# The layer-norm chains of an eight-core transformer block stack: two of four tiles scaled on ScalarE, sums by halves, fewer filler products

## The chip, the cores and the metric

The kernel runs on the 8 cores of one Trainium2 chip. Each core has its own batch element of x (512 tokens of 128 features, four tiles of 128x128) and does all four blocks on it; the cores exchange nothing, and each also computes one small global maximum over all eight batch elements for itself. The metric is the device time of the slowest core, in microseconds. The engines are TensorE (PE; its weight loads are PEld), VectorE (DVE), ScalarE (ACT), GpSimd (POOL) and SyncE (SP), which issues the DMAs.

## What is computed

```python
x = x + attn_a(layernorm(x))   # random-feature attention, 16 heads of 64, then an ELU feed-forward, two norms inside
x = x + ffn(layernorm(x))      # ffn(x): h = layernorm(x)*g+b; 16-head softmax attention; x + ctx@Wo;
                               #   m = layernorm(x)*g+b; 8 experts gelu(m@W1[e]+b1[e])@W2[e]+b2[e],
                               #   top 2 of 8 by softmax(m@Wg) weigh them; x + attention + experts
x = x + attn_b(layernorm(x))   # causal rotary attention, 16 heads of 8
x = x + ffn(layernorm(x))      # the same block and weights as the second line
# layernorm(x) = (x - mean) / sqrt(var + eps), over the 128 features of a token
# end of attn_a: out1 = ln(x + attention)*g1+b1 ; return ln(out1 + elu(out1@W1+b1)@W2+b2)*g2+b2
```

## The kernel before

The program is a chain of stages, each a `Block` with a stream of work for each engine, and a barrier of all engines behind it. The order on each engine is the order in which it is written; semaphores (`wait_ge`, `then_inc`) join the engines. There is no scheduler.

1. **The performer** (`performer_body`) is `attn_a`. At its end stands a serial tail: `out_ps` (attention products, 64 matmuls of 128x128 into bank 0), the sum with y into `r1`, the norm `q_norm1`, four transposes (L933), ScalarE's eviction (L735), the up products (L938), ELU, the down products (L943), the sum into `f2`, the norm `q_norm2`, gain and rest (L633, L636).
2. For each layer L0, L1, L2 a **front** (`attention_front`): the norm of x (names `L0f_`, `L1f_`, `L2f_`), four transposes of z (L1140), q and k products (L1146), then the parts of q and k are split, stacked and sent. L1 is the rotary layer. L0 and L2 norm twice, once for z and once for the value y that is added later; both powers come out of one GpSimd instruction of 8 columns (L1067).
3. `attention_main`, the softmax attention. No line of it is touched.
4. For L0 and L2 the **experts** (`L0e_`, `L2e_`): output projection, the norm of the sum in PSUM, four transposes (L1590), then for each expert 8 up products (L1620, 8 instructions) and 16 down products (L1629, 32 instructions), with the sum of expert e on VectorE (L1750) while TensorE does expert e+1. The last sum goes to x; in L2 one DMA stores it.

Every norm is one chain: VectorE takes statistics of four tiles (L115), writes one element of a tile that nothing reads (`gate`, L120), joins the statistics (L122), adds eps (L130); GpSimd raises to the power -0.5 (L108); VectorE subtracts the mean and scales, tile by tile (L138); TensorE transposes. Beside five of these chains TensorE runs `keep_busy` (L73): products of constants that no one reads, 24 at the program's start (left alone), then 30, 26 in each front, 28 in each expert block. They stand ahead of the transposes in TensorE's order.

## Time and profile before

| what | value |
|---|---|
| time, median of 2 runs | 568.81 us (562.83 and 574.78) |
| the profiled execution: its time | 541.07 us |
| its span on the slowest core (core 1) | 539.3 us |
| spans of the eight cores | 535.4 to 539.3 us |
| PE busy | 476.1 us (88%), 2672 matmuls |
| PE weight loads busy | 265.1 us (49%) |
| DVE busy | 289.4 us (54%) |
| ACT busy | 206.8 us (38%) |
| POOL busy | 52.4 us (10%) |
| fillers, L73, 188 of them | 26.6 us busy |

Busy shares are averages over stages with different limits. In the attention and expert stages TensorE is busy nearly all of the time. Between them stand the serial chains, in which the engines wait for each other in turn; those are what this change edits, and they are read from the timeline.

### The profile page before, as it was taken

How to read it: one execution, taken by the hardware profiler on the slowest of the kernel's cores; microseconds unless marked ns; L12 is line 12 of the kernel's file. 1: busy time of each engine (PE TensorE's matmuls, PEld its weight loads, DVE VectorE, ACT ScalarE, POOL GpSimd, SP SyncE). 2: the span in 40 equal slices, each digit the busy share in tenths (PEclk: the TensorE clock that was granted, in tenths of full speed). 3: DMA queues.
4: the chain of work that ended last, by engine and by line, in shares of the span. 5: the costliest groups of instructions: out<-in, count | busy, mean ns of one | idle time of the engine just before them, and what ended most of it. 6: DMA issues, size and time to landing. Idle time of an engine off the chain costs nothing. (4 is left out here: it accounts for less than half of the span.)

```text
span 539.3 us, 7139 instructions; the slowest of 8 cores (535.4 to 539.3 us)
## 1 busy us (share of the span) xinstructions
PE 476.1 (88%) x2672; PEld 265.1 (49%) x2672; DVE 289.4 (54%) x703; ACT 206.8 (38%) x282; POOL 52.4 (10%) x160
## 2 busy tenths in 40 slices
PE   6999899997975699989999968899768999899996
PEld 4554466542843223325777734444433332466775
DVE  3797775845455898704211265865169984232111
ACT  2334333113020356653444214256331668253331
POOL 2100000620021011100000000111011110000000
PEclk8999999998987879999999995899997999899999
DMA  6769000000000630000000006300035100000000
GB/s 167 193 147 259 15 1 1 2 1 0 1 0 1 219 89 2 2 0 1 2 0 2 0 30 194 90 3 3 0 105 162 47 2 2 1 0 1 0 1 19
DMA packets 27367, 23.84 MB, mean 44 GB/s; under 512 B 4222, under 2 KB 24518, under 8 KB 27334
## 3 DMA queue, kind: packets, MB, share of 16 engines
q1 hardware_dynamic: 27334, 23.40, 15.7%
q8 instruction: 21, 0.34, 0.3%
q14 instruction: 12, 0.10, 0.1%
HBM read 15.81 MB, written 7.34 MB: 43 GB/s over the span
## 5 line engine op out<-in xcount | busy, mean ns | idle before, releaser
L1307 DVE TENSOR_REDUCE L_row_max<-ps 128x1 f32<-128x512 f32 (+2 forms) x192 | 108.6, 615 | 18.6 <-PE ps L1380 10.2
L1344 ACT ACTIVATE L_probs_t<-ps 128x1024 f32<-128x1024 f32 (+1 forms) x96 | 85.3, 917 | 64.8 <-PE ps L1407 40.6
L1377 PE MATMUL ps<-k_stack,q_stack 128*128 128x512 bf16 (+2 forms) x192 | 69.4, 400 | 7.9 <-DVE L_row_max L1307 3.6
L1407 PE MATMUL ps<-q_stack,k_stack 128*128 128x512 bf16 (+1 forms) x192 | 53.8, 367 | 0.5 <-ACT L_probs_t L1344 0.5
L768 PE MATMUL ps<-q_stack 128*128 128x512 f32 x112 | 52.8, 599 | 0.0
L512 DVE TENSOR_REDUCE m_tile_max<-ps 128x1 f32<-128x1024 f32 x32 | 38.9, 1220 | 20.4 <-PE ps L768 20.2
L1377 PEld LDWEIGHTS ps<-k_stack,q_stack 128*128 128x128 bf16 x192 | 19.6, 103 | 53.9 <-DVE L_row_max L1307 25.5
L1423 PE MATMUL ps<-L_probs_t,v_stack 128*32 128x512 f32 (+3 forms) x384 | 46.0, 551 | 0.0
L73 PE MATMUL ps<-ones,identb 128*128 128x256 bf16 x188 | 26.6, 309 | 14.6 <-PEq L61 11.4
L1629 PEld LDWEIGHTS ps<-ffn_w,L2e_ht 128*128 128x128 f32 x256 | 29.7, 192 | 3.3 <-issue 3.3
L1629 PEld LDWEIGHTS ps<-ffn_w,L0e_ht 128*128 128x128 f32 x256 | 29.7, 192 | 3.3 <-issue 3.3
L1669 ACT ACTIVATE L0e_ht<-ps,ffn_b 128x512 f32<-128x512 f32 x32 | 21.6, 687 | 25.2 <-PE ps L1620 24.5
L1669 ACT ACTIVATE L2e_ht<-ps,ffn_b 128x512 f32<-128x512 f32 x32 | 21.6, 687 | 24.8 <-PE ps L1620 24.1
L73 PEld LDWEIGHTS ps<-ones,identb 128*128 128x128 bf16 x188 | 20.6, 111 | 19.7 <-issue 15.0
L768 PEld LDWEIGHTS ps<-q_stack 128*128 128x128 f32 x112 | 20.0, 190 | 20.8 <-issue 20.5
L1629 PE MATMUL ps<-ffn_w,L0e_ht 128*128 128x128 f32 x256 | 29.7, 275 | 0.0
L1629 PE MATMUL ps<-ffn_w,L2e_ht 128*128 128x128 f32 x256 | 29.7, 275 | 0.0
L1620 PE MATMUL ps<-L0e_xt,ffn_w 128*128 128x512 f32 x64 | 29.0, 597 | 0.7 <-DVE L0e_xt L1730 0.7
L1620 PE MATMUL ps<-L2e_xt,ffn_w 128*128 128x512 f32 x64 | 29.0, 596 | 0.7 <-DVE L2e_xt L1730 0.7
L1407 PEld LDWEIGHTS ps<-q_stack,k_stack 128*128 128x128 bf16 x192 | 16.5, 100 | 26.2 <-ACT L_probs_t L1344 10.7
L1750 DVE SCALAR_TENSOR_TENSOR L2e_acc<-ps,L2e_gate,L2e_acc 128x128 f32<-128x128 f32 x28 | 7.9, 344 | 34.8 <-PE ps L1629 34.7
L1750 DVE SCALAR_TENSOR_TENSOR L0e_acc<-ps,L0e_gate,L0e_acc 128x128 f32<-128x128 f32 x28 | 7.9, 344 | 34.8 <-PE ps L1629 34.7
(334 smaller groups left out, 586.1 us busy)
## 6 DMA issues: line engine op xcount, KB each, us to landing
L_q_parts<-L_front_parts SPq DMA_DIRECT2D x9, 384.0 KB, 3.9
L_k_parts<-L_front_parts SPq DMA_DIRECT2D x9, 384.0 KB, 4.2
q_stack<-L_q_parts SPq DMA_DIRECT2D x9, 288.0 KB
k_stack<-L_k_parts SPq DMA_DIRECT2D x9, 288.0 KB
x_every<-in_L_attn_a_x SPq DMA_DIRECT2D x8, 256.0 KB, 7.1
ffn_w<-in_L_ffn_W SPq DMA_DIRECT2D x1, 2048.0 KB
q_stack<-in_L_attn_a_Wk SPq DMA_DIRECT2D x1, 512.0 KB, 5.2
a_wq<-in_L_attn_a_Wq SPq DMA_DIRECT2D x1, 512.0 KB, 6.8
```

The lines of the kernel that those rows point to most:

```text
L73: nc.tensor.matmul(ps[:, bank, 0:2 * P], c["identb"][:], c["ones"][:].bitcast(BF16), start=True, stop=True)
L512: v.tensor_reduce(tmax[:, n:n + 1], flat2(features(n)), AX.X, ALU.max).then_inc(max_done, 1)
L768: last = nc.tensor.matmul(banks[:, half, :], cols, weights[:, half * 512:(half + 1) * 512], start=True, stop=True)
L1307: nc.vector.reduce_max(mx[:, s % 2, (h % 2) * QT + i:(h % 2) * QT + i + 1], ps[:, bank("scores", g, u), 0:keys(i)], AX.X).then_inc(use_don ...
L1344: nc.scalar.activation(pt[:, pt_slot(t, u), :, q0:SEQ], ps[:, 2 + 2 * (u % 2):4 + 2 * (u % 2), q0:SEQ], ACT.Exp, scale=scale).then_inc(exp ...
L1377: last = nc.tensor.matmul(ps[:, to, 0:keys(i)], qs[:, g, h, i * P:(i + 1) * P], ks[:, g, h, 0:keys(i)], start=True, stop=not causal)
L1407: last = nc.tensor.matmul(ps[:, pair, q0:SEQ], ks[:, t, h, kt * P:(kt + 1) * P], qs[:, t, h, q0:SEQ], start=True, stop=not causal)
L1423: last = nc.tensor.matmul(ps[32 * h:32 * h + 32, OUT_BANK, q0:SEQ], vs[:, t, kt, h, :], pt[:, pt_slot(t, QT * (h // 2) + kt), h % 2, q0:SE ...
L1620: nc.tensor.matmul(ps[:, UP_BANKS[f], :], w["w1"][:, e, f * P:(f + 1) * P], xt[:, par, :], start=True, stop=True).then_inc(up_ps, 1)
L1629: last = nc.tensor.matmul(ps[:, 4 + e % 2, i * P:(i + 1) * P], ht[:, e % 2, f, i * P:(i + 1) * P], w["w2"][:, e * FC + f, :], start=f == 0 ...
L1669: nc.scalar.activation(ht[:, e % 2, f, :], ps[:, UP_BANKS[f], :], ACT.Gelu_apprx_tanh, bias=w["b1"][:, e * FC + f:e * FC + f + 1]).then_in ...
L1750: last = v.scalar_tensor_tensor(dst, ps[:, 4 + e % 2, i * P:(i + 1) * P], gate[:, par, i, e:e + 1], acc[:, par, i, :], ALU.mult, ALU.add)
```

## The change

- **No gate.** The copy into `gate` is gone from every norm (15 of them).
- **Two of four tiles on ScalarE.** In `q_norm1`, the three fronts and the two expert blocks, VectorE subtracts the mean of tiles 2 and 3 (`centre`) before the power is waited for; when the power is there, VectorE scales tiles 0 and 1 as before and ScalarE multiplies tiles 2 and 3 in place (`activation` Copy with a scale from SBUF).
- **z's power first.** In L0 and L2 the 8-column power becomes two of 4 columns, that of z first. All four tiles of y are scaled after the second half of ht.
- **Sums by halves in two banks.** In the performer's tail the attention and down products of tiles 2 and 3 go to a second bank; the sum and the statistics of tiles 0 and 1 are taken first. The last four chunks of the attention products are done for tiles 0 and 1, and then for tiles 2 and 3. The last expert's tiles 2 and 3 go to another bank, and its sum starts at half; the final store is two DMAs.
- **The last norm is folded.** `q_norm2` has no product of its own: (f - mean) * gain in one instruction per tile ahead of the power, then times the power plus the rest.
- **Fewer fillers.** 30 to 24, 26 to 19 (three fronts), 28 to 20 (two expert blocks).

VectorE's order at the end of the performer (`q_` names are of its two norms, `x_every` holds r1, kept, f2 and x), before, from the down products on:

```order
L628 TENSOR_TENSOR x_every<-x_every,ps 128x512
L115 BN_STATS q_norm_stats<-x_every 128x6 x4
L120 COPY q_norm_gate<-minus_half 1x1
L122 BN_AGGR q_norm_mv<-q_norm_stats 128x2 x4
L130 TENSOR_SCALAR q_norm_var<-q_norm_mv 128x4
L138 TENSOR_SCALAR x_every<-x_every,q_norm_mv,q_norm_rstd 128x128 x4
L633 TENSOR_TENSOR x_every<-x_every,a_ln_g 128x512
L636 TENSOR_TENSOR x_every<-x_every 128x512
```

The same place now:

```order
L672 TENSOR_TENSOR x_every<-x_every,ps 128x256
L114 BN_STATS q_norm_stats<-x_every 128x6 x2
L672 TENSOR_TENSOR x_every<-x_every,ps 128x256
L114 BN_STATS q_norm_stats<-x_every 128x6 x2
L130 BN_AGGR q_norm_mv<-q_norm_stats 128x2 x4
L160 TENSOR_SCALAR q_norm_var<-q_norm_mv 128x4
L678 SCALAR_TENSOR_TENSOR x_every<-x_every,q_norm_mv,a_ln_g 128x128 x4
L684 SCALAR_TENSOR_TENSOR x_every<-x_every,q_norm_rstd 128x128 x4
```

The subtraction has moved ahead of the power, together with the gain (L678), and only L684 is left behind it.

VectorE's order in the front of layer 2, before:

```order
L115 BN_STATS L2f_norm_x_stats<-x_every 128x6 x4
L120 COPY L2f_norm_x_gate<-minus_half 1x1
L122 BN_AGGR L2f_norm_x_mv<-L2f_norm_x_stats 128x2 x4
L1093 TENSOR_SCALAR L2f_variances<-L2f_norm_x_mv 128x4
L1094 TENSOR_SCALAR L2f_variances<-L2f_norm_x_mv 128x4
L1097 TENSOR_SCALAR L_front_z<-x_every,L2f_norm_x_mv,L2f_two_rstd 128x128 x4
L1099 TENSOR_SCALAR y_all<-x_every,L2f_norm_x_mv,L2f_two_rstd 128x128
L1101 TENSOR_SCALAR L_front_ht<-ps,ffn_ln_g,ffn_ln_b 128x256
```

The same place now:

```order
L114 BN_STATS L2f_norm_x_stats<-x_every 128x6 x4
L130 BN_AGGR L2f_norm_x_mv<-L2f_norm_x_stats 128x2 x4
L1164 TENSOR_SCALAR L2f_variances<-L2f_norm_x_mv 128x4
L1165 TENSOR_SCALAR L2f_variances<-L2f_norm_x_mv 128x4
L139 TENSOR_SCALAR L_front_z<-x_every,L2f_norm_x_mv 128x128 x2
L1169 TENSOR_SCALAR L_front_z<-x_every,L2f_norm_x_mv,L2f_two_rstd 128x128 x2
L1172 TENSOR_SCALAR L_front_ht<-ps,ffn_ln_g,ffn_ln_b 128x256
L1176 TENSOR_SCALAR y_all<-x_every,L2f_norm_x_mv,L2f_two_rstd 128x128 x4
```

Two subtractions (L139) stand where VectorE had nothing to do but wait for GpSimd, and the first tile of y has moved behind ht.

```diff
 
+def statistics(norm, src, first, count):
+
+    for i in range(first, first + count):
+        last = norm.nc.vector.bn_stats(norm.stats[:, i, :], src[i])
+    if first + count == QT:
+        last.then_inc(norm.stats_done, 1)
+
+
...
+
+def join(norm, dve, k):
+
     nc = norm.nc
-    for i in range(QT):
-        last = nc.vector.bn_stats(norm.stats[:, i, :], src[i])
-    last.then_inc(norm.stats_done, 1)
-
-
     dve.wait_ge(norm.stats_done, k + 1)
-    nc.vector.tensor_copy(norm.gate[:, :], norm.half[0:1, 0:1])
     for i in range(QT):
         last = nc.vector.bn_aggr(norm.mv[:, i, :], norm.stats[:, i, :])
     last.then_inc(norm.aggr_done, 1)
     dve.wait_ge(norm.aggr_done, k + 1)
 
 
+def centre(norm, dve, tiles, src, dst):
+
+
+    for i in tiles:
+        last = norm.nc.vector.tensor_scalar(dst[i], src[i], norm.mv[:, i, 0:1], None, ALU.subtract)
+    last.then_inc(norm.centred, 1)
+
+
+def scale_centred(norm, act, tiles, dst, each):
+
+    act.wait_ge(norm.centred, 1)
+    act.wait_ge(norm.rstd_done, 1)
+    for i in tiles:
+        norm.nc.scalar.activation(dst[i], dst[i], ACT.Copy, scale=norm.rstd[:, i:i + 1]).then_inc(each, 1)
+
+
 def take_statistics(norm, dve, k, src):
 
...
     norm.nc.vector.tensor_scalar(norm.var[:, :], norm.mv[:, :, 1], norm.eps, None, ALU.add).then_inc(norm.var_done, 1)
 
 
-def normalise(norm, dve, k, src, dst, each=None):
+def normalise(norm, dve, k, src, dst, each=None, tiles=range(QT)):
 
     dve.wait_ge(norm.rstd_done, k + 1)
     dve.wait_ge(norm.var_done, k + 1)
-    for i in range(QT):
+    for i in tiles:
         last = norm.nc.vector.tensor_scalar(dst[i], src[i], norm.mv[:, i, 0:1], norm.rstd[:, i:i + 1],
                                             ALU.subtract, ALU.mult)
         if each is not None:
...
+    OUT_HALVES, DOWN_HALVES = (0, 2), (6, 0)
+
+    def halves(banks, half):
+        return ps[:, banks[half], 2 * half * P:(2 * half + 2) * P].rearrange("p (i e) -> p i e", i=2)
 
     with nc.Block() as block:
...
             first = [r1[:, i, :] for i in range(QT)]
-            dve.wait_ge(out_ps, 1)
-            v.tensor_tensor(r1[:], y_all, ps[:, 0, :].rearrange("p (i e) -> p i e", i=QT), ALU.add).then_inc(r1_ready, 1)
-            dve.wait_ge(r1_ready, 1)
-            take_statistics(norm1, dve, 0, first)
-            normalise(norm1, dve, 0, first, first).then_inc(n1_ready, 1)
+            for half in range(2):
+                two = slice(2 * half, 2 * half + 2)
+                dve.wait_ge(out_ps, half + 1)
+                v.tensor_tensor(r1[:, two, :], y_all[:, two, :], halves(OUT_HALVES, half), ALU.add).then_inc(r1_ready, 1)
+                dve.wait_ge(r1_ready, half + 1)
+                statistics(norm1, first, 2 * half, 2)
+            combine(norm1, dve, 0)
+            centre(norm1, dve, (2, 3), first, first)
...
             dve.wait_ge(kept_ready, 1)
-            v.tensor_tensor(f2[:], kept[:], ps[:, 6, :].rearrange("p (i e) -> p i e", i=QT), ALU.add).then_inc(f_ready, 1)
-            dve.wait_ge(f_ready, 1)
-            take_statistics(norm2, dve, 0, second)
-            normalise(norm2, dve, 0, second, second).then_inc(n2_ready, 1)
-            dve.wait_ge(n2_ready, 1)
-            v.tensor_tensor(f2[:], f2[:], wide_row("ln2_g"), ALU.mult).then_inc(g2_ready, 1)
-            dve.wait_ge(g2_ready, 1)
+            for half in range(2):
+                two = slice(2 * half, 2 * half + 2)
+                dve.wait_ge(down_ps, half + 1)
+                v.tensor_tensor(f2[:, two, :], kept[:, two, :], halves(DOWN_HALVES, half), ALU.add).then_inc(f_ready, 1)
+                dve.wait_ge(f_ready, half + 1)
+                statistics(norm2, second, 2 * half, 2)
+            combine(norm2, dve, 0)
+
+            for i in range(QT):
+                last = v.scalar_tensor_tensor(second[i], second[i], norm2.mv[:, i, 0:1], w["ln2_g"][:], ALU.subtract, ALU.mult)
+            last.then_inc(weighted, 1)
+            dve.wait_ge(weighted, 1)
+            dve.wait_ge(norm2.rstd_done, 1)
             dve.wait_ge(xb_ready, 1)
-            v.tensor_tensor(x_res, xb[:], f2[:], ALU.add)
+            for i in range(QT):
+                v.scalar_tensor_tensor(x_res[:, i, :], second[i], norm2.rstd[:, i:i + 1], xb[:, i, :], ALU.mult, ALU.add)
 
...
             rows_after = c["qs"][64:P, :, :, :].rearrange("p g h t -> p (g h t)").bitcast(F32)
             s_.activation(rows_after, c["ones"][64:P, 0:1].to_broadcast([64, GROUPS * GH * SEQ // 2]), ACT.Copy, scale=0.0)
+            scale_centred(norm1, act, (2, 3), [r1[:, i, :] for i in range(QT)], n1_scaled)
...
             for j in range(CH - 1):
                 spread_out(j)
-            for j in range(CH):
+            def chunk_products(j, half):
+                for i in (2 * half, 2 * half + 1):
+                    last = nc.tensor.matmul(ps[:, OUT_HALVES[half], i * P:(i + 1) * P], qf[:, i, j, :], pv[:, j, :],
+                                            start=i == 2 * half and j == 0, stop=j == CH - 1, skip_group_check=True)
+                if j == CH - 1:
+                    last.then_inc(out_ps, 1)
+
+
+            for j in range(4):
                 pe.wait_ge(scaled, j + 1)
                 if j == 0:
                     pe.wait_ge(pv_ready, 1)
                 if j == 3:
                     spread_out(CH - 1)
-                for i in range(QT):
-                    last = nc.tensor.matmul(ps[:, 0, i * P:(i + 1) * P], qf[:, i, j, :], pv[:, j, :],
-                                            start=i == 0 and j == 0, stop=j == CH - 1, skip_group_check=True)
-            last.then_inc(out_ps, 1)
-            keep_busy(nc, c, ps, 7, 30)
-            pe.wait_ge(n1_ready, 1)
+                chunk_products(j, 0)
+                if j == 1:
+                    chunk_products(0, 1)
+                if j > 0:
+                    chunk_products(j, 1)
+            for half in range(2):
+                for j in range(4, CH):
+                    pe.wait_ge(scaled, j + 1)
+                    chunk_products(j, half)
+            keep_busy(nc, c, ps, 7, 24)
             for i in range(QT):
+                if i == 0:
+                    pe.wait_ge(n1_ready, 1)
+                if i >= 2:
+                    pe.wait_ge(n1_scaled, i - 1)
                 last = nc.tensor.transpose(ps[:, 5, i * P:(i + 1) * P], r1[:, i, :], c["ident"][:])
...
-            last.then_inc(down_ps, 1)
+                    last = nc.tensor.matmul(ps[:, DOWN_HALVES[i // 2], i * P:(i + 1) * P], ht[:, c_, i * P:(i + 1) * P],
+                                            w["w2"][:, c_, :], start=i % 2 == 0 and c_ == 0, stop=c_ == FC - 1,
+                                            skip_group_check=True)
+                    if c_ == FC - 1 and i % 2 == 1:
+                        last.then_inc(down_ps, 1)
 
...
-            nc.gpsimd.tensor_tensor(twice[:].rearrange("p a i -> p (a i)"), pre[:].rearrange("p a i -> p (a i)"),
-                                    c["half"][:], ALU.pow).then_inc(twice_ready, 1)
+            for which in (1, 0):
+                nc.gpsimd.tensor_tensor(twice[:, which, :], pre[:, which, :], c["half"][:, 0:QT],
+                                        ALU.pow).then_inc(twice_ready, 1)
 
...
             v.tensor_scalar(pre[:, 0, :], norm_x.mv[:, :, 1], 1e-5, None, ALU.add)
             v.tensor_scalar(pre[:, 1, :], norm_x.mv[:, :, 1], 1.0 + 1e-5, 1e-10, ALU.mult, ALU.add).then_inc(pre_ready, 1)
+            centre(norm_x, dve, (2, 3), xs, zs)
             dve.wait_ge(twice_ready, 1)
-            for i in range(QT):
+            for i in range(2):
                 v.tensor_scalar(zs[i], xs[i], norm_x.mv[:, i, 0:1], twice[:, 1, i:i + 1],
                                 ALU.subtract, ALU.mult).then_inc(z_ready, 1)
-            v.tensor_scalar(ys[0], xs[0], norm_x.mv[:, 0, 0:1], twice[:, 0, 0:1], ALU.subtract, ALU.mult)
             dve.wait_ge(zt_ps, 2)
             v.tensor_scalar(ht[:, 2 * P:SEQ], ps[:, 6, 2 * P:SEQ], w["ln1_g"][:, 0:1], w["ln1_b"][:, 0:1],
                             ALU.mult, ALU.add).then_inc(ht_kept, 1)
-            for i in range(1, QT):
+            dve.wait_ge(twice_ready, 2)
+            for i in range(QT):
                 v.tensor_scalar(ys[i], xs[i], norm_x.mv[:, i, 0:1], twice[:, 0, i:i + 1], ALU.subtract, ALU.mult)
...
         s = nc.scalar
+        act.wait_ge(norm_x.centred, 1)
+        if rope:
+            act.wait_ge(norm_x.rstd_done, 1)
+        else:
+            act.wait_ge(twice_ready, 1)
+        for i in (2, 3):
+            power = norm_x.rstd[:, i:i + 1] if rope else twice[:, 1, i:i + 1]
+            s.activation(z[:, i, :], z[:, i, :], ACT.Copy, scale=power).then_inc(z_scaled, 1)
         act.wait_ge(zt_ps, 1)
         if rope:
             s.copy(ht[:, 0:2 * P], ps[:, 0, 0:2 * P]).then_inc(ht_ready, 1)
...
     @block.tensor
     def _(pe):
-        keep_busy(nc, c, ps, 7, 26)
+        keep_busy(nc, c, ps, 7, 19)
         for i in range(QT):
-            pe.wait_ge(z_ready, i + 1)
+            pe.wait_ge(z_ready if i < 2 else z_scaled, i % 2 + 1)
...
 
+    def down_bank(e, i):
+
+        return UP_BANKS[0] if e == EXPERTS - 1 and i >= 2 else 4 + e % 2
+
...
                 output_products(nc, pe, c, w, a, ps, ctx_all, ct, ct_ps, ct_ready, ct_kept, o_ps)
             if slot == 3:
-                keep_busy(nc, c, ps, UP_BANKS[3], 28)
+                keep_busy(nc, c, ps, UP_BANKS[3], 20)
                 for i in range(QT):
-                    pe.wait_ge(z_ready, i + 1)
...
                 for f in range(FC):
-                    last = nc.tensor.matmul(ps[:, 4 + e % 2, i * P:(i + 1) * P], ht[:, e % 2, f, i * P:(i + 1) * P],
+                    last = nc.tensor.matmul(ps[:, down_bank(e, i), i * P:(i + 1) * P], ht[:, e % 2, f, i * P:(i + 1) * P],
                                             w["w2"][:, e * FC + f, :], start=f == 0, stop=f == FC - 1)
+                if e == EXPERTS - 1 and i == 1:
+                    last.then_inc(last_half, 1)
             last.then_inc(down_ps, 1)
 
...
 
-            dve.wait_ge(down_ps, n + 2)
+            if e == EXPERTS - 1:
+                dve.wait_ge(last_half, 1)
+            else:
+                dve.wait_ge(down_ps, n + 2)
             if e == 0:
                 dve.wait_ge(acc_ready, b + 1)
                 dve.wait_ge(gate_ready, b + 1)
             else:
                 dve.wait_ge(added, n + 2)
             for i in range(QT):
+                if e == EXPERTS - 1 and i == 2:
+                    dve.wait_ge(down_ps, n + 2)
                 dst = acc[:, par, i, :] if e < EXPERTS - 1 else tile_of(x_res, b * QT + i)
-                last = v.scalar_tensor_tensor(dst, ps[:, 4 + e % 2, i * P:(i + 1) * P], gate[:, par, i, e:e + 1],
+                last = v.scalar_tensor_tensor(dst, ps[:, down_bank(e, i), i * P:(i + 1) * P], gate[:, par, i, e:e + 1],
                                               acc[:, par, i, :], ALU.mult, ALU.add)
-            last.then_inc(added, 1)
+                if e == EXPERTS - 1 and i % 2 == 1:
+                    last.then_inc(summed, 1)
+            if e < EXPERTS - 1:
+                last.then_inc(added, 1)
...
         def _(sp):
-            for b in range(BATCHES):
-                sp.wait_ge(added, b * EXPERTS + (EXPERTS + 2))
-                sp.dma_start(out_v[:, bass.ds(b, 1), :, :].rearrange("p a i e -> p (a i) e"),
-                             tiles_of(x_res, b)).then_inc(stored, 16)
-
-            sp.wait_ge(stored, 16 * BATCHES)
+            for half in range(2):
+                sp.wait_ge(summed, half + 1)
+                sp.dma_start(out_v[:, 0, 2 * half:2 * half + 2, :], x_res[:, 2 * half:2 * half + 2, :]).then_inc(stored, 16)
+
```

## Rows read from the trace of the kernel before

**Rows 1.** Spans and granted clock of the cores, the slowest one.
```profile
core 1: 539.3 us, clock 0.943
```

**Rows 2.** Timeline of core 1, q_norm1: start us, us, engine, line, operation [idle before].
```profile
139.96 4.73 PE L927 MATMUL ps<-m_query_exponents,a_query_features 128*128 128x128 f32 x40
...
146.35 0.14 DVE L120 COPY q_norm_gate<-minus_half 1x1 f32<-1x1 f32 x1
...
147.06 1.02 POOL L108 TENSOR_TENSOR q_norm_rstd<-q_norm_var,minus_half 128x4 f32<-128x4 f32 x1 [35.18 <-DVE q_norm_var L130]
...
149.28 0.66 PE L933 MATMUL ps<-ident,x_every 128*128 128x128 f32 x4 [1.32 <-DVE x_every L138]
...
150.96 5.24 PE L938 MATMUL ps<-x_every,a_w 128*128 128x512 f32 x8 [1.02 <-ACT x_every L735]
```

**Rows 3.** Timeline of core 1, q_norm2.
```profile
159.94 0.69 DVE L628 TENSOR_TENSOR x_every<-x_every,ps 128x512 f32<-128x512 f32 x1 [1.25 <-PE ps L943]
...
162.28 1.02 POOL L108 TENSOR_TENSOR q_norm_rstd<-q_norm_var,minus_half 128x4 f32<-128x4 f32 x1 [9.03 <-DVE q_norm_var L130]
...
165.21 0.69 DVE L636 TENSOR_TENSOR x_every<-x_every 128x512 f32<-128x512 f32 x1
```

**Rows 4.** Timeline of core 1, front of layer 0.
```profile
167.23 4.91 PE L73 MATMUL ps<-ones,identb 128*128 128x256 bf16 x26 [7.33 <-PEq L61]
...
168.92 1.64 POOL L1067 TENSOR_TENSOR L0f_two_rstd<-L0f_variances,minus_half 128x8 f32<-128x8 f32 x1 [5.62 <-DVE L0f_variances L1094]
...
171.98 0.60 PE L1140 MATMUL ps<-ident,L_front_z 128*128 128x128 f32 x4
```

**Rows 5.** Timeline of core 1, experts of layer 0.
```profile
244.41 3.22 PE L73 MATMUL ps<-ones,identb 128*128 128x256 bf16 x28
...
246.25 1.01 POOL L108 TENSOR_TENSOR L0e_norm_rstd<-L0e_norm_var,minus_half 128x4 f32<-128x4 f32 x1 [18.72 <-DVE L0e_norm_var L130]
...
247.76 1.28 PE L1590 MATMUL ps<-ident,L0e_z 128*128 128x128 f32 x4
```

**Rows 6.** Timeline of core 1, front of layer 1.
```profile
313.37 1.01 POOL L108 TENSOR_TENSOR L1f_norm_x_rstd<-L1f_norm_x_var,minus_half 128x4 f32<-128x4 f32 x1 [66.12 <-DVE L1f_norm_x_var L130]
314.42 1.11 DVE L138 TENSOR_SCALAR L_front_z<-x_every,L1f_norm_x_mv,L1f_norm_x_rstd 128x128 f32<-128x128 f32 x4 [1.12 <-POOL L1f_norm_x_rstd L108]
314.82 1.10 PE L1140 MATMUL ps<-ident,L_front_z 128*128 128x128 f32 x4
```

**Rows 7.** The chain that ended last, core 1, front of layer 2: start us, us, what.
```profile
393.58 1.65 POOL L2f_two_rstd L1067
...
395.65 1.11 PE ps L1140 x4
```

**Rows 8.** Timeline of core 1, experts of layer 2.
```profile
469.45 4.25 PE L73 MATMUL ps<-ones,identb 128*128 128x256 bf16 x28
...
471.33 1.01 POOL L108 TENSOR_TENSOR L2e_norm_rstd<-L2e_norm_var,minus_half 128x4 f32<-128x4 f32 x1 [19.39 <-DVE L2e_norm_var L130]
...
473.54 0.60 PE L1590 MATMUL ps<-ident,L2e_z 128*128 128x128 f32 x4
```

**Rows 9.** Timeline of core 1, the last sum and the store.
```profile
534.54 1.13 DVE L1750 SCALAR_TENSOR_TENSOR x_every<-ps,L2e_gate,L2e_acc 128x128 f32<-128x128 f32 x4 [2.44 <-PE ps L1629]
535.69 0.41 SPq L1767 DMA_DIRECT2D out_x<-x_every  x1
```

**Rows 10.** Timeline of core 1, a GpSimd fill beside a norm's tiles.
```profile
102.01 3.51 POOL L459 MEMSET k_stack<- 64x4096 f32 x1
...
104.34 2.44 DVE L138 TENSOR_SCALAR q_stack<-x_every,m_norm_mv,m_norm_rstd 128x128 f32<-128x128 f32 x4
```

**Rows 11.** Timeline of core 1: ScalarE's eviction of 256 columns with scale and bias.
```profile
396.27 0.56 ACT L1122 ACTIVATE L_front_ht<-ps,ffn_ln_b,ffn_ln_g 128x256 f32<-128x256 f32 x1 [7.35 <-PE ps L1140]
```

**Rows 12.** Timeline of core 0: the up products of the performer.
```profile
147.72 3.67 PE L938 MATMUL ps<-x_every,a_w 128*128 128x512 f32 x8 [1.02 <-ACT x_every L735]
```

**Rows 13.** Windows of core 1: stretch, us, busy time of each engine, granted clock (PEclk), DMA.
```profile
152.00:153.00 1.00, 1.00 (x3) 0.48 (x2) 0.00 (x0) 0.00 (x0) 1.00 (x1) 0.50 0.00 0
```

35 lines of the change are left out of this document (26 added, 9 removed).

## The prediction

> **What bounds the kernel now.** I read the spans of the cores first: all eight lie between 535.4 and 539.3 us, so no core waits for another and the slowest, core 1 [rows 1], stands for all. The page has TensorE busy 88% of the span; the attention and expert stages, some 500 us of it, are not touched but for the last sum. Next the chain of waits: it runs through TensorE's products and, between them, through a piece in which each engine waits for the one before it, as statistics, GpSimd's power, VectorE's tiles, transposes [rows 7]. Then the timeline of each norm that the change edits: the performer's two [rows 2, 3], three fronts [rows 4, 6, 7], two expert blocks [rows 5, 8]. In each I measure against X, the end of GpSimd's power, when the last transpose ends. What is saved there is saved from the end, since the stage behind waits for it; seven places of 0.5 to 1.5 us can't be more than some 8 us of 541.
>
> The profiled execution took 541.07 us (span 539.3), the two timed ones 562.83 and 574.78, median 568.81: the timed ones lie 22 to 34 us above the profiled one, for the same program. The sum below is made on the profiled one and taken off the median. About 2% (11.4 us) is what a measurement of this kernel can tell from no change.
>
> **Edits with one answer.** The gate copy takes 0.14 us at most [rows 2]; I take 0.07 at each place of a serial chain. Of the eight norms at the start only the first (0.07) is ahead of all else; the other seven are beside TensorE's products. Fillers write a bank that nothing reads; taking some away costs nothing unless the clock answers (below). GpSimd's product chain with kept waits for two more tiles and still ends microseconds ahead of its use. The later y tiles in the fronts wait for the second power and stand behind ht, where VectorE waits for ScalarE anyway: nothing.
>
> **Sums by halves.** q_norm1: the products end at 144.69 (139.96 + 4.73) and the gate starts at 146.35 [rows 2], so sum and statistics take 1.66. The sum of 512 columns takes 0.69 [rows 3], the statistics the other 0.94 or so. Of the second half, 256 columns are 0.35 to 0.69, taken 0.45, and two statistics 0.5: 0.98 instead of 1.66. The first half needs 0.95 us and the second half's last four chunks, 16 instructions at 0.118 (4.73 / 40), give it 1.9: covered. With the gate, **0.75**. q_norm2: only the last four instructions (0.47) lie between the halves, so the first half's work is mostly uncovered. 0 to 0.47, taken 0.23, with the gate **0.3**. Last sums: four tiles take 1.13 [rows 9], two take 0.6, so 0.53 each in layers 0 and 2 (the instruction has the same form): **1.06**. The store: from its issue at 535.69 to the span's end are 3.6 us [rows 1, 9] of issue, transfer and wait; halving the bytes behind the last sum saves 0 to 1.8, and a fixed part surely is most of it: **0.4**.
>
> **z's power first.** The 8-column power takes 1.64 [rows 4], the 4-column one 1.01 [rows 5]: 0.63 in the two fronts that have it.
>
> **Two tiles on ScalarE.** Before, in layer 1's front, X is 314.38, the four tiles end at 315.53 and the transposes at 315.92 [rows 6], X + 1.54, 0.39 behind the last tile. An ACTIVATE of 128 columns from SBUF with a scale is not in the trace; 256 columns with scale and bias take 0.56 [rows 11], so 0.28 to 0.56 each, taken 0.42, two in 0.84. VectorE's two take 0.6. The last tile is then there at X + 0.88 and the transposes end at X + 1.27, if the subtraction is done by X.
>
> The Trainium skill ("ScalarE: Activation LUTs", What ACT_TABLE_LOAD costs) gives 186 ns + 0.833 ns per column, 93 ns more for a pointer operand and as much overlap; by an estimate from it two tiles take 0.68 us and the sum would be some 0.7 us larger over five places. No row here shows this form.
>
> **Is it done by X?** The two subtractions start right behind the variance, and GpSimd's power starts about when the second one does. Both read and write SBUF. The one stretch of the trace where such tiles meet a long GpSimd instruction: the fill from 102.01 ends at 105.52; tiles that begin at 104.34 take 2.44 us for four instead of 1.11 [rows 6, 10], and the extra 1.33 is the rest of the fill (1.18) and a little more. So these tiles stood until GpSimd was done. I take it that a power holds them as well: the second subtraction runs only after X (0.34 later), and the power is held 0.1 by the first. Against it: a fill writes all the time, a power of four columns hardly touches memory, and no row shows a power beside such tiles. The bounds are thus 0 and this.
>
> The Trainium skill ("SBUF — State Buffer", Who interferes with whom) speaks against the change here: VectorE and GpSimd share a port pair, whoever issues first holds it for the whole instruction and the other stands; `tensor_scalar` in its two-port mode takes it, and an instruction with two SBUF inputs meets a GpSimd instruction that reads. By that rule the trace agrees with the fill, and the case held below is the one it gives; ScalarE never waits, and tiles read from PSUM don't either.
>
> Place by place, gain held / free:
> - q_norm1: before, transposes end at 149.94 = X + 1.86 [rows 2]. Free: VectorE's two at X + 0.64, four transposes of 0.66, X + 1.33: 0.53. Held: last tile at X + 1.22, end X + 1.63, less 0.1: 0.13.
> - q_norm2: before, X is 163.30 and the end 165.90 [rows 3], 2.60. Free: four fused instructions (1.13 by [rows 9]) lie under the power, four more behind it: 1.16, gain 1.44. Held: three of the first four run after X (0.86), end X + 2.05, less 0.1: 0.45. This is the largest term and the one that the question moves most.
> - Front of layer 0: TensorE is the bound. 26 fillers take 4.91, 0.189 each, and the transposes end at 172.58 though the power ended at 170.56 [rows 4]. 19 fillers end at 170.82; tiles are there by 170.74 (free) or 171.18 (held). The transposes take 0.6, or 1.2 at that pace: end 171.4 to 172.0. **0.8** in both.
> - Experts of layer 0: X + 1.78 [rows 5] becomes X + 1.27, the source is PSUM: 0.51 + 0.07. **0.58** in both.
> - Front of layer 1: free 0.27 + 0.07 = 0.34. Held: end X + 1.61, less 0.1, plus 0.07: -0.10.
> - Front of layer 2: X + 1.53 [rows 7], power 0.63, gate 0.07. Free 0.96, held 0.52.
> - Experts of layer 2: 28 fillers took 4.25 and held the transposes, which ended at 474.14; the power had ended at 472.34 [rows 8]. 20 end by 472.5, so now the tiles bound it: 472.27 + 1.27 = 473.54. **0.60** in both.
>
> Sum held: 0.07 + 0.75 + 0.13 + 0.3 + 0.45 + 0.8 + 0.58 - 0.10 + 0.52 + 0.60 + 1.06 + 0.4 = **5.6 us**. Sum free: 0.07 + 0.75 + 0.53 + 0.3 + 1.44 + 0.8 + 0.58 + 0.34 + 0.96 + 0.60 + 1.06 + 0.4 = **7.8 us**.
>
> **Forecast, chance 0.42: held.** 568.81 - 5.6 = **563.2 us** (535.5 in an execution like the profiled one), 1% faster.
>
> **Rival 1, 0.33: free.** GpSimd's power leaves VectorE alone. 568.81 - 7.8 = 561.0 (533.3), 1.4% faster. For it: what the power does is arithmetic, not traffic. Against it: the fill.
>
> **Rival 2, 0.12: the clock falls, slower.** With fewer fillers TensorE idles longer ahead of the transposes: some 0.9 us in layer 0's experts, where the fillers now end at 246.7 and the first tile comes at 247.6, against 0.13 before [rows 5]. On core 1 the up products of the performer came after idle stretches of 1.32 and 1.02 us and took 5.24 us [rows 2], at a granted clock of 0.50 (the 1.2 GHz level) in their middle [rows 13]; on core 0 the same eight took 3.67 [rows 12]. That is 1.57 more per place, and 0.6 for transposes at that level: 2.2. At all six places of fewer fillers 13.2, less 5.6: 568.81 + 7.6 = 576.4. From three places on it eats the whole gain. Against it: core 0 had the same 1.02 us of idleness ahead of those products and did them at the quick pace [rows 12]; and in q_norm1 the idle stretches get shorter, not longer, because the tiles come earlier by more than the fillers lost. In layer 0's front the clock is low for all of the fillers already; the risk is that it rises later.
>
> **Rival 3, 0.13: more than the sum, or another spread.** Core 1 gets back its 1.57 at the up products because the idle stretch ahead of them is shorter. 7.8 + 1.57 = 9.4: 559.4. In this case too belongs that the executions timed are quicker ones than before.
>
> **How the numbers follow.** The time is that of the forecast, 563.2. No case by itself reaches 11.4 us of gain, but three executions of one program lay between 541.07 and 574.78, and a median of a few moves with them: a quick one with the full gain is 533, a slow one with the smaller gain 569. The range is 533 to 571; it holds the first two cases, and the third unless its executions are all quick; rival 2 is left outside but for its mild form. Chances: faster by over 2% 0.22 (half of rival 3, and the spread of the others), within 2% 0.71, slower by over 2% 0.07 (rival 2 with low levels that last into the experts' down products).
>
> **What would show it.** In the changed profile: no gate; from the last product to the join 1.0 us in q_norm1; the second subtraction of a front lasting about 1 us, or its successor starting late (held), or both done 0.3 us into the power (free); the power still 1.0 us; in q_norm2 about 2.0 (held) or 1.2 (free) from X to the end; ScalarE's two tiles in 0.84; transposes ending X + 1.27 in both expert blocks; PEclk at 1.0 behind the transposes outside layer 0's front. The prediction is wrong if the low clock level appears in the first expert's products, if ScalarE's tiles take over 1.1 us, or if a half of a sum has to wait for its bank.

## Result and the profile after

| kernel | median us (executions) | ratio to the kernel before, 95% interval |
|---|---|---|
| before | 542.46 (10, 541.51 to 574.78) | |
| changed | 536.65 (11, 534.46 to 548.31) | 0.9896 [0.9878, 0.9914] |
| changed, on a second chip beside its own runs of before | 536.1 and 536.66 (four more from 556.44 to 557.7 left out, of before two at 561.14 and 561.45) | 0.9882 [0.9853, 0.9911] |

The change takes 1.0 to 1.2% off, 5.6 to 6.4 us: real, and inside the 2% band. The forecast was 563.2 us from a base of 568.81. The two executions behind that base, 562.83 and 574.78, were outliers: of eight later ones of the same program seven took 541.51 to 543.59 us, as the profiled one (541.07) did, and one 559.53.

On two further chips (runs e1 to e4 and e11 to e14) cores 0 to 3 were granted a lower clock than cores 4 to 7 in every kernel, before too (552.15 and 550.89 us), so there I compare the mean span of cores 4 to 7, with its standard error, over the executions below 560 us.

From the page of the changed kernel: span, busy times, the granted clock in 40 slices, and two of the costliest groups (busy us, mean ns, idle time before).

```profile
span 535.6 us, 7045 instructions; the slowest of 8 cores (528.7 to 535.6 us)
PE 468.6 (87%) x2611; PEld 260.5 (49%) x2629; DVE 287.9 (54%) x692; ACT 210.9 (39%) x294; POOL 53.5 (10%) x162
PEclk8999999998888789998999995899987999989999
L73 PE MATMUL ps<-ones,identb 128*128 128x256 bf16 x145 | 21.9, 319 | 12.6 <-PEq L61 9.4
L1708 PE MATMUL ps<-L0e_xt,ffn_w 128*128 128x512 f32 x64 | 30.7, 626 | 0.7 <-DVE L0e_xt L1823 0.7
```

The unread products fell from 188 to 145 and from 26.6 to 21.9 us busy. Against that the 64 up products of layer 0's experts (L1708, L1620 before) take 626 ns each on the slowest core, where it was 597. Nothing in the change touches them; the timeline below shows where the difference lies.

Timeline of core 0, the performer's first norm, changed kernel (start, duration, engine, line, operation, idle before); it answers to [rows 2].

```profile
141.74 4.73 PE L971 MATMUL ps<-m_query_exponents,a_query_features 128*128 128x128 f32 x40
146.31 2.78 PE L73 MATMUL ps<-ones,identb 128*128 128x256 bf16 x24
146.51 0.42 DVE L654 TENSOR_TENSOR x_every<-y_all,ps 128x256 f32<-128x256 f32 x1 [0.85 <-PE ps L971]
146.97 0.49 DVE L114 BATCH_NORM_STATS2 q_norm_stats<-x_every 128x6 f32<-128x128 f32 x2
147.49 0.38 DVE L130 BATCH_NORM_AGGREGATE q_norm_mv<-q_norm_stats 128x2 f32<-128x6 f32 x4
147.98 0.48 DVE L139 TENSOR_SCALAR x_every<-x_every,q_norm_mv 128x128 f32<-128x128 f32 x2
148.15 1.02 POOL L108 TENSOR_TENSOR q_norm_rstd<-q_norm_var,minus_half 128x4 f32<-128x4 f32 x1 [34.34 <-DVE q_norm_var L160]
149.21 0.60 DVE L168 TENSOR_SCALAR x_every<-x_every,q_norm_mv,q_norm_rstd 128x128 f32<-128x128 f32 x2 [0.75 <-POOL q_norm_rstd L108]
149.26 0.69 ACT L148 ACTIVATE x_every<-x_every,q_norm_rstd 128x128 f32<-128x128 f32 x2 [12.61 <-POOL q_norm_rstd L108]
149.86 0.66 PE L998 MATMUL ps<-ident,x_every 128*128 128x128 f32 x4 [0.77 <-DVE x_every L168]
151.54 3.67 PE L1003 MATMUL ps<-x_every,a_w 128*128 128x512 f32 x8 [1.02 <-ACT x_every L784]
```

The chain is as drawn up, with one surprise. The two subtractions take 0.48 us although the power runs beside them for 0.31 of it: they are not held. From X (149.17, the end of GpSimd's power) to the end of the transposes are 1.35 us, where it was 1.86; from the products' end (146.47) to the join 1.02. ScalarE's two tiles take 0.69 us. The Trainium skill ("ScalarE: Activation LUTs", What ACT_TABLE_LOAD costs) gave 0.68 for them by the estimate in the prediction, and the trace agrees; the 0.84 of the sum was too much.

The second norm, same core and view, answers to [rows 3].

```profile
161.66 1.13 DVE L678 SCALAR_TENSOR_TENSOR x_every<-x_every,q_norm_mv,a_ln_g 128x128 f32<-128x128 f32 x4
161.83 1.05 POOL L108 TENSOR_TENSOR q_norm_rstd<-q_norm_var,minus_half 128x4 f32<-128x4 f32 x1 [7.78 <-DVE q_norm_var L160]
162.97 1.14 DVE L684 SCALAR_TENSOR_TENSOR x_every<-x_every,q_norm_rstd 128x128 f32<-128x128 f32 x4 [0.18 <-DVE x_every L678]
```

Four fused instructions lie under the power, the other four end at X + 1.23 instead of X + 2.60. So "free" is what happened here too.

At the end of the program the last sum and the store, core 4, answer to [rows 9].

```profile
530.62 2.18 SPq L1868 DMA_DIRECT2D out_x<-x_every  x2
531.77 0.61 DVE L1848 SCALAR_TENSOR_TENSOR x_every<-ps,L2e_gate,L2e_acc 128x128 f32<-128x128 f32 x2 [1.18 <-PE ps L1717]
```

From the last sum's end to the end of the span are 3.18 to 3.21 us on the eight cores, and 3.62 to 3.64 before: 0.44 from the store.

**Where the clock answered.** Core 4 of the changed kernel, its slowest: the performer, layer 0's experts and layer 2's experts, TensorE alone.

```profile
144.63 2.78 PE L73 MATMUL ps<-ones,identb 128*128 128x256 bf16 x24
148.19 0.66 PE L998 MATMUL ps<-ident,x_every 128*128 128x128 f32 x4 [0.77 <-DVE x_every L168]
149.87 5.37 PE L1003 MATMUL ps<-x_every,a_w 128*128 128x512 f32 x8 [1.02 <-ACT x_every L784]
...
240.47 2.35 PE L73 MATMUL ps<-ones,identb 128*128 128x256 bf16 x20
243.76 0.86 PE L1678 MATMUL ps<-ident,L0e_z 128*128 128x128 f32 x4 [0.95 <-DVE L0e_z L168]
245.36 5.37 PE L1708 MATMUL ps<-L0e_xt,ffn_w 128*128 128x512 f32 x8 [0.73 <-DVE L0e_xt L1823]
...
465.51 2.35 PE L73 MATMUL ps<-ones,identb 128*128 128x256 bf16 x20
468.81 0.87 PE L1678 MATMUL ps<-ident,L2e_z 128*128 128x128 f32 x4 [0.95 <-DVE L2e_z L168]
470.41 5.37 PE L1708 MATMUL ps<-L2e_xt,ffn_w 128*128 128x512 f32 x8 [0.73 <-DVE L2e_xt L1823]
```

Core 4 of the kernel before, layer 0's experts:

```profile
239.97 4.44 PE L73 MATMUL ps<-ones,identb 128*128 128x256 bf16 x28
244.25 0.60 PE L1590 MATMUL ps<-ident,L0e_z 128*128 128x128 f32 x4
245.58 3.67 PE L1620 MATMUL ps<-L0e_xt,ffn_w 128*128 128x512 f32 x8 [0.73 <-DVE L0e_xt L1730]
```

All three times the first eight up products of the changed kernel take 5.37 us instead of 3.67. In the middle of the second group the windows of this core show the granted clock (third number from the end) at 0.50, the 1.2 GHz level:

```profile
247.00:248.00 1.00, 1.00 (x2) 0.40 (x2) 0.00 (x0) 0.66 (x1) 0.00 (x0) 0.50 0.00 0
```

I counted this over all cores. In the performer's up products 2 of 8 cores had the low level before and 5 of 8 after (cores 2, 3, 4, 5, 7). In layer 0's experts it was none before and 3 of 8 after (cores 1, 4, 5), in layer 2's none before and 2 of 8 after (cores 0, 4).

What a fall costs is read from the piece of the timeline around it, up to the first statistics of the next norm. From the performer's first norm to layer 0's front it is 20.26 us without a fall and 21.05 to 21.11 with one: 0.8, not the 1.70 of the products, since these cores have less of the low level later in the same piece. From the norm of layer 0's experts to layer 1's front it is 66.21 us without and 67.91 with one, and from the norm of layer 2's experts to the end 68.16 and 69.85: the whole 1.70. On the mean of the eight cores the three pieces are 0.50, 0.64 and 0.43 us longer than without falls, 1.6 in all. Core 4 has all three falls, 4.2 us, and is the slowest core, whose time counts.

### The profile page after: what moved, and what is told of

Read it like the earlier page. It is cut to its first block and busy times, and to the rows that moved or that the text cites. A ratio compares the mean times of both kernels' runs of the same rounds, so it can differ in the third digit from the quotient of the medians.

```text
span 535.6 us, 7045 instructions; the slowest of 8 cores (528.7 to 535.6 us)
## 1 busy us (share of the span) xinstructions
PE 468.6 (87%) x2611; PEld 260.5 (49%) x2629; DVE 287.9 (54%) x692; ACT 210.9 (39%) x294; POOL 53.5 (10%) x162
## 5 line engine op out<-in xcount | busy, mean ns | idle before, releaser
L1457 PE MATMUL ps<-k_stack,q_stack 128*128 128x512 bf16 (+3 forms) x184 | 65.3, 395 | 11.0 <-DVE L_row_max L1387 4.2
L1487 PE MATMUL ps<-q_stack,k_stack 128*128 128x512 bf16 (+3 forms) x182 | 51.3, 364 | 1.8 <-ACT L_probs_t L1424 0.7
L73 PE MATMUL ps<-ones,identb 128*128 128x256 bf16 x145 | 21.9, 319 | 12.6 <-PEq L61 9.4
L1708 PE MATMUL ps<-L0e_xt,ffn_w 128*128 128x512 f32 x64 | 30.7, 626 | 0.7 <-DVE L0e_xt L1823 0.7
L1708 PE MATMUL ps<-L2e_xt,ffn_w 128*128 128x512 f32 x64 | 30.7, 626 | 0.7 <-DVE L2e_xt L1823 0.7
L1487 PEld LDWEIGHTS ps<-q_stack,k_stack 128*128 128x128 bf16 x192 | 16.7, 101 | 26.6 <-ACT L_probs_t L1424 10.7
L1404 DVE RECIPROCAL L_recip_sum<-ps 128x16 f32<-128x16 f32 x12 | 3.1, 254 | 41.6 <-PE ps L1512 41.6
```

The costliest lines, as they stand in the source:

```text
L73: nc.tensor.matmul(ps[:, bank, 0:2 * P], c["identb"][:], c["ones"][:].bitcast(BF16), start=True, stop=True)
L1457: last = nc.tensor.matmul(ps[:, to, 0:keys(i)], qs[:, g, h, i * P:(i + 1) * P], ks[:, g, h, 0:keys(i)], start=True, stop=not causal)
L1487: last = nc.tensor.matmul(ps[:, pair, q0:SEQ], ks[:, t, h, kt * P:(kt + 1) * P], qs[:, t, h, q0:SEQ], start=True, stop=not causal)
L1708: nc.tensor.matmul(ps[:, UP_BANKS[f], :], w["w1"][:, e, f * P:(f + 1) * P], xt[:, par, :], start=True, stop=True).then_inc(up_ps, 1)
```

## Experiments

Every run has runs of the kernel before on its own chip. The unread products are counted at six places: the performer's first norm, three fronts, two expert blocks.

### The unread products

e1: all three counts back. e3: experts alone. e2: the kernel before with the new counts and nothing else.

```diff
 e1, on the changed kernel
-            keep_busy(nc, c, ps, 7, 24)          # performer, first norm
+            keep_busy(nc, c, ps, 7, 30)
-        keep_busy(nc, c, ps, 7, 19)              # fronts
+        keep_busy(nc, c, ps, 7, 26)
-                keep_busy(nc, c, ps, UP_BANKS[3], 20)   # experts; e3: only this one, 26
+                keep_busy(nc, c, ps, UP_BANKS[3], 28)
 e2, on the kernel before: 30 to 24, 26 to 19, 28 to 20
 e6: 30, 19, 26.   e7: 30, 19, 20.   e10: 30, 23, 26.
```

> The changed kernel with the unread products put back to 30 (first performer norm), 26 (fronts) and 28 (expert blocks). Theory C (the clock ate part of the gain: with fewer fillers TensorE idles ahead of the transposes and the 1.2 GHz level falls into the first expert's products, 1.69 us on each core that has it, three of eight cores in layer 0's experts of the changed kernel): no core has the low level between the experts' input and layer 1's front (62.2 us on all eight, where cores 1, 4 and 5 took 63.9), and the time falls by 1 us or more against the changed kernel: ratio to the kernel before 0.988 or less. Theory N (the clock is the same either way, the savings of the fronts are lost in the attention stage's own waits): the fillers only delay the transposes, by up to 0.8 us in layer 0's front: ratio 0.990 to 0.992, 0 to 1 us slower than the changed kernel.

> The kernel before with 24, 19 and 20 unread products instead of 30, 26 and 28 and nothing else. Theory C: low clock level in front of or inside the first up products of an expert block on several cores (none before), 1.7 us each, against 0.8 us saved in layer 0's front and about 0.5 in layer 2's experts: ratio 1.001 to 1.004. Theory N: only the savings, ratio 0.998.

> The changed kernel with 26 unread products instead of 20 in the expert blocks alone. At 0.152 us each they end 0.9 us later, just when the first scaled tile comes. Theory C: the stage from the experts' input to layer 1's front is 62.2 us on all eight cores, time 0.5 to 1.5 us below the changed kernel, ratio 0.987 to 0.9885. Theory N: no difference to the changed kernel, 0.9895.

| kernel | median us | cores 4 to 7, mean span | against before |
|---|---|---|---|
| before | 552.15 | 539.94 ± 0.35 | |
| e2, before with fewer | 555.31 | 543.58 ± 0.38 | +3.6 |
| e1, changed with all back | 545.63 | 534.38 ± 0.17 | -5.6 |
| e3, changed with 26 in the experts | 545.49 | 532.85 ± 0.20 | -7.1 |

e2 is the plain test, since it edits three numbers: theory C expected up to 1.004, theory N 0.998, and it came out 1.006. By medians e1 and e3 stand at 0.988 of before, where theory C had 0.988 or less for both and theory N 0.990 or more for e1 and 0.9895 for e3; the changed kernel itself was not run on this chip. Timeline of core 4, e2:

```profile
145.91 2.78 PE L73 MATMUL ps<-ones,identb 128*128 128x256 bf16 x24
150.68 0.66 PE L933 MATMUL ps<-ident,x_every 128*128 128x128 f32 x4 [1.98 <-DVE x_every L138]
152.36 5.29 PE L938 MATMUL ps<-x_every,a_w 128*128 128x512 f32 x8 [1.02 <-ACT x_every L735]
```

All eight cores of e2 have the low level here. In e1 none has, and cores 4 to 7 of e1 and e3 take 66.2 us from the norm of layer 0's experts to layer 1's front, as without a fall. What e1 gives back in the clock it pays in part in the fronts, where 26 unread products hold the transposes: in layer 2's front three of its cores 4 to 7 take 5.9 to 6.0 us to the end of ht, and those of e3 4.5 to 5.1.

Then the places apart:

> The changed kernel as it is, once more, beside the three runs that follow on the same chip. Both theories: ratio to the kernel before 0.988 to 0.991. It is what the others are compared with.

> The changed kernel with the unread products back to 30 in the performer's first norm and to 26 in the expert blocks; the fronts keep their 19. Theory C (the missing unread products let the 1.2 GHz level into the stages behind): the performer's stage, 35.1 us from its first denominator to layer 0's front in the changed kernel, falls to about 33.6, and the first expert of layer 0 never runs at the low level on an undisturbed die; together 1.5 to 3 us below the changed kernel, ratio to the kernel before 0.985. Theory N (the fillers don't matter): equal to the changed kernel within 0.5 us.

> The changed kernel with 30 unread products instead of 24 in the performer's first norm alone. Theory C: performer stage 33.6 us instead of 35.1, ratio to the kernel before 0.987. Theory N: the 30 end 0.7 us after the 24 did, still ahead of the first scaled tile or close to it, stage 35.1, ratio as the changed kernel's, 0.9895.

e7: 535.46 us, 0.9858 [0.9837, 0.9880]; e6: 534.96 us, 0.9854 [0.9834, 0.9875]; the changed kernel beside them 0.9882. Means over all cores' spans: 531.6 changed (two executions), 530.8 ± 0.5 e7, 530.1 ± 0.3 e6. So 30 instead of 24 is worth about 0.8 us and 26 in the experts about as much again, 1.5 together, the low end of the 1.5 to 3 I had put down and near the 1.6 that the three pieces gave. Each of these steps is smaller than one interval; what shows the mechanism is the count. Core 4 of e6, a later run of it:

```profile
143.16 3.44 PE L73 MATMUL ps<-ones,identb 128*128 128x256 bf16 x30
146.71 0.66 PE L998 MATMUL ps<-ident,x_every 128*128 128x128 f32 x4
148.38 3.67 PE L1003 MATMUL ps<-x_every,a_w 128*128 128x512 f32 x8 [1.02 <-ACT x_every L784]
```

With 30 the transposes follow within 0.11 us. The count of cores with the low level in these up products, over all profiles:

| performer's first norm | unread products | TensorE idle ahead of the transposes, us | cores with the low level |
|---|---|---|---|
| chain of before | 30 | 1.32 | 2 of 8 |
| chain of before (e2) | 24 | 1.98 | 8 of 8 |
| changed (the changed kernel 5 and, repeated, 8; e3 2, e8 4) | 24 | 0.77 | 19 of 32 |
| changed (e1, e6 three times, e7, e9, e10, e11) | 30 | 0.11 | 0 of 64 |
| no ScalarE tiles (e4) | 24 | 1.28 | 4 of 8 |
| no ScalarE tiles (e12) | 30 | 0.63 | 1 of 8 |
| whole sums (e5) | 24 | 1.49 | 8 of 8 |
| whole sums (e13) | 30 | 0.83 | 4 of 8 |

In each pair the fewer unread products have the more falls. With the count kept at 30, a longer chain alone brings falls: 0 of 64 with 0.11 us of idle time, 1 of 8 with 0.63, 4 of 8 with 0.83. The idle time doesn't order all rows, though: 1.32 in the kernel before gave 2 of 8, 0.77 gave 19 of 32. It is a frequency: kernels with the same code here gave 2, 4, 5 and 8 of 8 (in the last one cores 2, 3, 6 and 7 were granted less all along; without that profile it is 11 of 24).

In the first up products of layer 0's experts none of 80 cores has the low level with 26 or 28 unread products (ten profiles of the changed kernel's variants), and in layer 2's 2 of 80, both in e12, where the chain is longer. With 20 it was 3 of 8 and 2 of 8 in the changed kernel, 2 of 8 and 1 of 8 in e7 and again in e8.

### The fronts

> The kernel with 30, 19 and 26 unread products once more, as the base of the two that follow: ratio to the kernel before 0.985 to 0.987.

> The kernel with 30, 19 and 26 unread products, but the three fronts as in the kernel before: one power of eight columns, all four z tiles on VectorE, 26 unread products. Theory P (a front passes on what it saves): the prediction's terms 0.8, 0.34 and 0.96 less the gate copies that stay out, 0.07 each, make it 1.9 us slower than its base, ratio to the kernel before 0.989. Theory A (the attention stage absorbs it: of 1.36 us that layer 0's front gained on its first row maxima 0.44 were left at the end, in layer 2 0.09 of 1.20): 0.5 to 1.0 us slower, 0.9865 or 0.987, nearly all of it from layer 1's front, whose gain kept 0.8 of 1.1.

> The kernel with 30, 23 and 26 unread products: four more in each front than its base. Theory C (idle time of TensorE ahead of the transposes costs clock in the stage behind): a little faster than its base or equal, ratio 0.984 to 0.986. Theory N: four fillers at the low level are 0.76 us in layer 0's front, where they hold the transposes: 0.3 to 0.8 us slower, 0.987.

e9 has one power of eight columns, all z tiles on VectorE and 26 unread products in the fronts, the rest as e6. e6: 534.94 us, 0.9858 [0.9834, 0.9883]. e9: 538.46, 0.9908 [0.9882, 0.9933]. e10: 535.12, 0.9853 [0.9832, 0.9875]. Undoing the fronts costs 3.5 us; theory A is out, and P was too low. By stages, from the first statistics to the start of VectorE's part of ht: at equal clock level (1.00 at its start) layer 1's front takes 3.85 us, before 4.19, saving 0.34; layer 2's 3.92, before 4.89, saving 0.97. The prediction's free terms were 0.34 and 0.96. Layer 0's front meets both levels; on the mean of the cores it is 1.0 us shorter in e6 than before (term 0.8). So the chains of the fronts give about what P had. What e9 loses beyond it goes with a lower clock: over layer 1's attention stage its cores were granted 0.82 to 0.86, those of e6 0.85 to 0.90. Why is not shown; the kernel before, with the same three fronts, had 0.84 to 0.89. e10's median equals e6's, but its mean span is 1.2 us longer (531.5 ± 0.3 against 530.4 ± 0.3): four more unread products in the fronts brought nothing.

### What holds VectorE

```diff
 e8, on the changed kernel (conditions shortened)
+            if layer 1: nc.gpsimd.memset(side[:], 0.0)                                   # 512 columns
+            if layer 0: nc.gpsimd.tensor_tensor(side[:, 0, 0:16], ones, ones, ALU.pow)   # 16 columns
+            if layer 2: nc.gpsimd.tensor_tensor(side[:], ones4, ones4, ALU.mult)         # 512 columns
```

> The changed kernel with one GpSimd instruction more in each front, begun at the same moment as VectorE's two subtractions and ahead of the power: layer 0 a power of 16 columns, layer 1 a fill of 512 columns, layer 2 a product of 512 columns (two SBUF inputs). Their results are read by nobody. The prediction's step 'held': VectorE's subtractions last or start late until GpSimd is done, in all three. 'Free' (what the changed kernel showed for a power of 1.0 us: 0.48 for two): 0.48 us beside the power. If it is the write traffic that holds them, they stand beside the fill (as four tiles took 2.44 us instead of 1.11 behind a fill of 3.5 us) and perhaps beside the product. The time itself is later by the added instructions, some 1.5 to 4 us in all.

Timeline of core 3, the three fronts in order:

```profile
162.32 0.47 DVE L139 TENSOR_SCALAR L_front_z<-x_every,L0f_norm_x_mv 128x128 f32<-128x128 f32 x2
162.49 2.90 POOL L1142 TENSOR_TENSOR L0f_side<-ones 128x16 f32<-128x16 f32 x1 [4.20 <-DVE L0f_variances L1174]
...
309.32 0.82 DVE L139 TENSOR_SCALAR L_front_z<-x_every,L1f_norm_x_mv 128x128 f32<-128x128 f32 x2
309.48 0.59 POOL L1137 MEMSET L1f_side<- 128x512 f32 x1 [65.17 <-DVE L1f_norm_x_var L160]
...
392.61 1.29 DVE L139 TENSOR_SCALAR L_front_z<-x_every,L2f_norm_x_mv 128x128 f32<-128x128 f32 x2
392.78 1.04 POOL L1144 TENSOR_TENSOR L2f_side<-ones 128x512 f32<-128x512 f32 x1 [21.29 <-DVE L2f_variances L1174]
```

Beside a power of 2.90 us the subtractions take 0.47, as if alone. Beside a fill of 0.59 they take 0.82, beside a product of 1.04 they take 1.29. In both of these VectorE's second tile ends within 0.1 us after GpSimd is done; all eight cores show the same three times. The Trainium skill ("SBUF — State Buffer", Who interferes with whom) has the first to issue hold the port pair for its whole instruction: the trace agrees for fill and product, and not for the power, and the measurement decides. Whether it is the kind of operation or its few columns (16 against 512) that leaves VectorE free was not separated. The one execution took 546.62 us with the instructions added.

### The terms one by one

> The changed kernel with all four tiles of each norm scaled by VectorE again, none by ScalarE; the fold of the last performer norm, the halves, the split power and the fewer fillers stay. In each of the six places the transposes then end about 0.5 us (X + 1.8 instead of X + 1.3, X the end of GpSimd's power); in layer 0's front less, TensorE's fillers bound it. If every place passes its loss on: about 2.5 us slower than the changed kernel, ratio 0.994. If the attention stage absorbs what the fronts give (as 1.36 us in layer 0's front shrank to 0.44 by the stage's end): only the first performer norm and the two expert blocks count, 1.5 us, ratio 0.9925.

> The changed kernel with the waits for both halves ahead of the first half's sum, in the two performer norms and at the end of each expert block; banks and instructions stay. By the prediction's terms the halves are worth 0.68 (first norm), 0.23 (second), 2 x 0.53 (last sums) and up to 0.4 (the store in two pieces: the first piece now starts 0.3 us ahead of the second instead of 1.5). So 2.0 to 2.4 us slower than the changed kernel if each term stands and nothing answers, ratio to the kernel before 0.9935. If the longer idle stretch ahead of the transposes also lets the low clock level in (theory C), 1 to 2 us more: 0.996. If the halves' work was hidden anyway: 0.9895.

e4: 549.96 us against 552.15, cores 4 to 7 537.15 ± 0.14, 2.8 below before. The experts' chain from the first statistics to the start of VectorE's eviction takes 4.42 us instead of 4.00. e5 has one execution that can be compared, 542.09 us beside 536.1 and 536.66 of the changed kernel; that settles no size (five of its eight cores also had the low level in layer 2's experts), so both were done again on e6 as the base, with e11 for the fold:

```diff
 e11: the last norm as before (waits left out)
-                last = v.scalar_tensor_tensor(second[i], second[i], norm2.mv[:, i, 0:1], w["ln2_g"][:], ALU.subtract, ALU.mult)
-                v.scalar_tensor_tensor(x_res[:, i, :], second[i], norm2.rstd[:, i:i + 1], xb[:, i, :], ALU.mult, ALU.add)
+            normalise(norm2, dve, 0, second, second).then_inc(weighted, 1)
+            v.tensor_tensor(f2[:], f2[:], wide_row("ln2_g"), ALU.mult).then_inc(weighted, 1)
+            v.tensor_tensor(x_res, xb[:], f2[:], ALU.add)
 e12 (e4): no ScalarE tiles, tiles=range(QT) everywhere
 e13 (e5): both halves awaited ahead of the first half's sum
+            dve.wait_ge(out_ps, 2)      # and down_ps, 2; and down_ps, n + 2 for the last expert
```

> The kernel with 30, 19 and 26 unread products, the base of the three that follow on the same chip. Ratio to the kernel before 0.985 to 0.987.

> That base with the performer's last norm unfolded: four normalised tiles, one product with the weight, one sum, each behind the one before, as in the kernel before. The prediction's term for the fold with GpSimd's power leaving VectorE free is 1.44 us, with VectorE held 0.45. The power is now seen to leave VectorE free, so 1.3 to 1.5 us slower than the base, ratio to the kernel before 0.988 to 0.989; nothing behind it but layer 0's front, so no clock in it, or up to 1 us more if the later front meets a worse place of the clock's pattern.

> That base with all four tiles of every norm on VectorE. By the prediction's terms without power and gate: 0.53 (first performer norm), 0.2 (front 0, with the fillers no longer the bound 0.5), 0.51 (experts 0), 0.27, 0.26 and 0.53: 2.3 to 2.6 us slower than the base, ratio to the kernel before 0.990. If the longer idle stretch ahead of the transposes costs clock as well, 1 us more, 0.992.

> That base with the waits for both halves ahead of the first half's sum, in the two performer norms and in both last sums. Terms 0.68, 0.23 and 2 x 0.53, the store in two pieces keeps its 0.4: 2.0 us slower than the base, ratio to the kernel before 0.989; with clock lost behind the longer idle stretch in front of the transposes 0.991.

| kernel | median us | cores 4 to 7 | against the base | expected |
|---|---|---|---|---|
| before | 550.89 | 540.30 ± 0.25 | +7.7 | |
| base (e6) | 543.03 | 532.56 ± 0.45 | | |
| e11, norm unfolded | 544.30 | 534.89 ± 0.36 | +2.3 | 1.3 to 1.5 |
| e12, no ScalarE tiles | 546.48 | 536.85 ± 0.17 | +4.3 | 2.3 to 2.6 |
| e13, whole sums | 546.27 | 536.02 ± 0.26 | +3.5 | 2.0 |

By medians the three are +1.3, +3.4 and +3.2. In e11 the piece from the first norm's first statistics to layer 0's front grew on the eight cores from 20.26 to 21.60 us: 1.34 for the fold, near the free term (1.44).

ScalarE's tiles and the sums cost more than their chains. In e13 the performer's tail is 1.05 us longer where no core falls and each last sum costs 0.52 (66.73 us instead of 66.21 in layer 0), 2.1 in all, as expected. In e12 the pieces at equal level lose about 1.7: 0.29 each in the performer's tail and in the fronts of layers 1 and 2, 0.42 in each expert block, nothing clear in layer 0's front. The falls add to that: in e13's profile three of cores 4 to 7 have one in the performer, about 0.6 us on their mean; in e12's core 4 has one there and cores 4 and 7 one in layer 2's experts, about 1.1. What is left of +3.5 and +4.3 stays open. The three and e9 together come to more than the whole gain of the base, in part because e9 and e12 undo the same tiles in the fronts, so they are not to be added up.

## Why the prediction was right or wrong

**The base, wrong.** This is the step that failed: "568.81 - 5.6 = 563.2" took the median of two executions that lay 12 us apart as the program's level, although the profiled one stood 22 to 34 us lower. The ordinary level was that of the profiled one: a median of 542.46 us over ten executions, seven of the eight later ones at 541.51 to 543.59. The changed kernel then ran at 536.65, 27 us below the forecast, while 535.5 had been written down for an execution like the profiled one and 537.37 was measured.

**Held, wrong.** "I take it that a power holds them as well" reasoned from a fill to a power. A power of even 2.90 us holds nothing (e8). So the mechanism of rival 1 was right, and its terms mostly too. Pieces of the timeline at one clock level, before and in e6 (layer 0's front is a mean over the cores, at mixed levels):

| piece | before us | e6 us | gain | free terms |
|---|---|---|---|---|
| performer, end of the attention products to layer 0's front | 21.54 | 18.96 | 2.58 | 3.02 |
| front of layer 0, to the end of ht | 6.05 | 5.09 | 0.96 | 0.80 |
| experts of layer 0, to layer 1's front | 67.14 | 66.21 | 0.93 | 1.11 |
| front of layer 1, to the end of ht | 4.62 | 4.28 | 0.34 | 0.34 |
| front of layer 2, to the end of ht | 5.44 | 4.47 | 0.97 | 0.96 |
| experts of layer 2, to the end | 69.57 | 68.16 | 1.41 | 1.53 |

Two sizes were off. In the performer each part came as drawn up (the join of the statistics 1.01 us after the products instead of 1.74, the transposes 1.35 behind X instead of 1.86, the second norm's end 1.23 behind X instead of 2.60), but of the 0.51 us at the transposes only 0.29 arrive at layer 0's front (e12: 19.25 us there instead of 18.96). In the experts the transposes end at X + 1.37 and not X + 1.27: VectorE's two tiles, which it reads from PSUM there, end at X + 0.76, and in the fronts, from SBUF, at X + 0.64. So each expert chain gained 0.47 us, not 0.58 and 0.60. ScalarE's two tiles took 0.69, not 0.84.

**The clock, wrong in its exclusion.** Rival 2 had the mechanism: the idle stretch in the experts became 0.95 us as it said (0.9), and 1.57 for the up products was near the 1.70 measured. The other 0.6, for transposes at the low level, did not come: on core 4 they take 0.86 us with the falls behind them, as in e6. It was set at 0.12 because "in q_norm1 the idle stretches get shorter" and core 0 had shown no fall. With 0.77 us of idle time ahead of the transposes the fall came on 19 of 32 cores; before, with 1.32, on 2 of 8. Why the shorter stretch had it at least as often stays open, with one profile of before. What I read off two cores was a frequency, not a limit; and I priced it as all places or none, when it came in part of the places on part of the cores.

**The sum, near by luck.** 5.6 was forecast and 5.6 to 6.4 measured, but from other parts: held waits that did not exist would have cost 2.2 of the free 7.8, and in their place the clock took 1.4 to 2.2. The pieces above gain 7.2 us at one level, and e6, with the two counts restored, stands at 0.9854 and 0.9858 of before, 7.7 to 7.9 us; the difference of some 0.6 is not explained. The falls of the changed kernel cost 1.6 us on the mean core. Rival 3 found no place: its core 1 did run quickly in the performer, other cores lost the same.

**A better version.** e6 (30, 19, 26) ran at 534.96 and 534.94 us, the first 1.4 us under the changed kernel's executions beside it. Its gain over the changed kernel is inside the intervals of the ratios. It rests on the means over cores (530.1 against 531.6 us) and on the counts.

## What to carry to other kernels

Cutting work that nobody reads, to match a shorter wait, was not free on TensorE here: look on all eight cores at the granted clock of the products behind it, and count how many show the low level, since one core shows only luck and the slowest core is the one that had all of it. Ahead of a sum, ask which of the times shown is the program's ordinary one; where the profiled execution lies far below two timed ones, both levels belong among the cases. And whether one GpSimd operation holds VectorE is measured for that operation: its length did not tell.

## What the runs showed of the hardware

Beside GpSimd's power VectorE's subtractions ran free (0.47 us under one of 2.90), beside a fill or product of 512 columns they waited to its end (0.82 under 0.59, 1.29 under 1.04). In the performer the low clock level came behind idle stretches of 0.77 and 1.02 us on 19 of 32 cores and, with the first of these closed to 0.11, on none of 64 at that place. A fall there cost 0.8 us by the next norm, one in the experts' first up products 1.7.
